# Softmax in the attention slots of a gated cross-attention block: row maximum as the exponential's bias, row sum accumulated by the exponential

### What does this kernel compute?

```python
def attention(hidden_q, hidden_kv, mask, position_bias, Wq, Wk, Wv, Wo):   # 32 x 64 rows, 32 heads of 128
    q, k, v = (hidden_q @ Wq), (hidden_kv @ Wk), (hidden_kv @ Wv)          # split into heads
    score = einsum('bqhd,bkhd->bhqk', q, k) * scale + position_bias
    score = where(mask, score, -inf)
    probs = where(mask, softmax(score), 0)
    return einsum('bhqk,bkhd->bqhd', probs, v).reshape(b, lq, h * dh) @ Wo
x = x + tanh(g_xattn) * attention(layernorm(x), ctx, mask, bias, Wq, Wk, Wv, Wo)
x = x + tanh(g_ffn) * (layernorm(x) @ weight.T + ffn_bias + lora(layernorm(x)))
```

### Which lines change?

POOL's subtraction and DVE's sum are taken out. DVE's maximum is written negated, and ACT takes the exponential in four passes of 128x64, each with its column of the maxima as bias and its column of the sums as accumulator output. ACT waits for the maximum instead of the subtraction, and for the inverse of the slot before, since it now writes the sums.

```diff
--- before.py
+++ after.py
@@ -347,8 +347,8 @@
         vo_free, v_free, ot_b, ot_sum, acc_done = sem("vo_free"), sem("v_free"), sem("ot_b"), sem("ot_sum"), sem("acc_done")
         gate_done, exp_done, var_done, pow_done, bias_done = (
             sem(f"{m}_done") for m in ("gate", "exp", "var", "pow", "bias"))
-        score_b_done, score_done, max_done, shift_done, sum_done, inv_done, rscale_done, prob_done = (
-            sem(f"{m}_done") for m in ("score_b", "score", "max", "shift", "sum", "inv", "rscale", "prob"))
+        score_b_done, score_done, max_done, inv_done, rscale_done, prob_done = (
+            sem(f"{m}_done") for m in ("score_b", "score", "max", "inv", "rscale", "prob"))
         product_in, sums_in, weights_in = ([sem(f"{m}_in{i}") for i in range(2)] for m in ("product", "sums", "weights"))
         mix_done, mix_hi, mix_lo, mix_hi_saved, mix_lo_saved = (
             sem(f"mix_{m}") for m in ("done", "hi", "lo", "hi_saved", "lo_saved"))
@@ -1030,8 +1030,12 @@
                 hi(ot[n % OT_BUFS][0][:, :], attn[:, :], ot_hi)
 
             def exps(n):
-                act.wait_ge(shift_done, n + 1)
-                hi(score[:, :, :], score[:, :, :], exp_done, ACT.Exp)
+                wait(act, inv_done, n)
+                act.wait_ge(max_done, n + 1)
+                for t in range(PB):
+                    last = act.activation(score[:, t, :], score[:, t, :], ACT.Exp, bias=row_max[:, t:t + 1],
+                                          accum_out=row_sum[:, t:t + 1])
+                last.then_inc(exp_done, 1)
 
             def turn(norm, b, t):
                 job = ("turn", norm, b, t)
@@ -1235,7 +1239,7 @@
                                                         op0=ALU.mult, op1=ALU.add)
                     last.then_inc(done, 1)
                     dve.wait_ge(done, n + 1)
-                dve.tensor_reduce(row_max[:, :], score[:, :, :], X, ALU.max).then_inc(max_done, 1)
+                dve.tensor_reduce(row_max[:, :], score[:, :, :], X, ALU.max, negate=True).then_inc(max_done, 1)
 
             def attention(n):
                 dve.wait_ge(ot_b, n + 1)
@@ -1243,8 +1247,6 @@
 
             def row_scales(n):
                 dve.wait_ge(exp_done, n + 1)
-                dve.tensor_reduce(row_sum[:, :], score[:, :, :], X, ALU.add).then_inc(sum_done, 1)
-                dve.wait_ge(sum_done, n + 1)
                 dve.reciprocal(row_inv[:, :], row_sum[:, :]).then_inc(inv_done, 1)
 
             def statistics(norm, b, pair):
@@ -1510,12 +1512,6 @@
                 pool.wait_ge(mix_hi, 2 * r + k + 1)
                 lo(t[:, :], t[:, :], mixed_hi[:, :], mix_lo)
 
-            def shift(n):
-                pool.wait_ge(max_done, n + 1)
-                pool.tensor_tensor(score[:, :, :], score[:, :, :],
-                                   row_max[:, :].unsqueeze(2).to_broadcast([P, PB, S]),
-                                   ALU.subtract).then_inc(shift_done, 1)
-
             def attention(n):
                 pool.wait_ge(ot_hi, n + 1)
                 lo(ot[n % OT_BUFS][1][:, :], attn[:, :], ot[n % OT_BUFS][0][:, :], ot_lo)
@@ -1549,7 +1545,6 @@
                     mixed_rest(n - 1, 0)
                 if sums_at(n):
                     deviations(*sums_at(n))
-                shift(n)
                 if n == 0:
                     weights_k(1)
                 else:
```

### Where does the old version spend its time?

One profiled execution on the slowest core, in us unless ns is written; L12 is line 12 of the kernel. 1 busy time (PEld: TensorE's weight loads), 2 busy tenths in 40 slices (PEclk: granted clock), 3 DMA queues, 4 the chain that ended last, 5 costly groups with the idle time before them and its releaser, 6 DMA issues.

```text
span 1723.4 us, 25737 instructions
## 1 busy us (share of the span) xinstructions
PE 1701.1 (99%) x8522; PEld 1436.2 (83%) x8522; DVE 1224.5 (71%) x2648; ACT 693.3 (40%) x1473; POOL 902.0 (52%) x1187
## 2 busy tenths in 40 slices
PE   8999999999999999999999999999999999999998
PEld 6788888888888888888888888888888888888886
DVE  5777767777676665666777777577777777777775
ACT  5545556554334442444333433233333333333331
POOL 5767767765566653654455653454534444343431
PEclk9999999999999999999999999999999999999999
DMA  7777778766677774756777776586766666666541
GB/s 278 270 258 271 260 267 288 270 244 226 211 241 240 251 235 158 257 210 236 250 248 286 274 277 237 169 319 244 267 224 242 220 228 247 224 218 242 198 142 44
DMA packets 162856, 407.95 MB, mean 237 GB/s; under 512 B 15554, under 2 KB 56642, under 8 KB 162724
## 3 DMA queue, kind: packets, MB, share of 16 engines
q1 hardware_dynamic: 162580, 406.05, 67.3%
q10 hardware_dynamic: 144, 0.26, 0.0%
HBM read 313.97 MB, written 92.27 MB: 236 GB/s over the span
## 4 chain that ended last, share of the span: by engine, by line
PE 89%; DVE 4%; issue 2%; POOL 2%; ACT 1%; DMA 1%; SPq 0%; DVEq 0%; ACTq 0%; POOLq 0%
PE vo_bank L396 12%; PE vo_bank L398 12%; PE vo_bank L397 12%; PE q_bank L396 7%; PE q_bank L398 7%; PE q_bank L397 7%; PE k_bank L397 6%; PE k_bank L398 6%; PE k_bank L396 6%; PE s_two L401 5%; PE pv_two L401 4%; PE s_two L402 2%; PE pv_two L402 2%; DVE score L1233 1%; DVE pv_two L1213 1%
## 5 line engine op out<-in xcount | busy, mean ns | idle before, releaser
L1515 POOL TENSOR_TENSOR score<-score,row_max 128x256 f32<-128x256 f32 x128 | 78.8, 616 | 553.8 <-DVE row_max L1238 553.8
L1426 POOL TENSOR_TENSOR ot_lo<-attn,ot_hi 128x512 fp32r<-128x512 f32 x128 | 165.8, 1296 | 174.9 <-ACT ot_hi L928 174.9
L1024 ACT ACTIVATE attn<-pv_two 128x512 f32<-128x512 f32 x128 | 76.6, 599 | 374.5 <-PE pv_two L402 374.4
L396 PE MATMUL q_bank<-xt_hi,wq 128*128 128x512 f32 x512 | 208.4, 407 | 0.0
L398 PE MATMUL q_bank<-xt_hi,wq 128*128 128x512 f32 x512 | 200.7, 392 | 0.0
L397 PE MATMUL q_bank<-xt_lo,wq 128*128 128x512 f32 x512 | 200.0, 391 | 0.0
L396 PE MATMUL k_bank<-ct_hi,wk 128*128 128x512 f32 x512 | 199.5, 390 | 0.3 <-DVE ct_lo L1151 0.3
L397 PE MATMUL k_bank<-ct_lo,wk 128*128 128x512 f32 x512 | 199.2, 389 | 0.0
L398 PE MATMUL k_bank<-ct_hi,wk 128*128 128x512 f32 x512 | 199.2, 389 | 0.0
L396 PE MATMUL vo_bank<-wo,ot_hi 128*128 128x512 f32 x496 | 193.1, 389 | 1.0 <-POOL ot_lo L1426 1.0
L398 PE MATMUL vo_bank<-wo,ot_lo 128*128 128x512 f32 x496 | 193.0, 389 | 0.0
(11 more groups left out here) (218 smaller groups left out, 4201.8 us busy)
## 6 DMA issues: line engine op xcount, KB each, us to landing
wq<-wq_split SPq DMA_DIRECT2D x96, 512.0 KB, 3.3
wk<-wk_split SPq DMA_DIRECT2D x96, 512.0 KB, 3.6
wo<-wo_split SPq DMA_DIRECT2D x96, 512.0 KB, 5.6
wv<-wv_mixed SPq DMA_DIRECT2D x32, 1024.0 KB, 7.8
wv<-wv_split SPq DMA_DIRECT2D x24, 1024.0 KB, 6.9
raw_bias<-in_pair_bias SPq DMA_DIRECT2D x64, 256.0 KB, 5.9
wq_split<-wq SPq DMA_DIRECT2D x32, 512.0 KB, 2.9
wk_split<-wk SPq DMA_DIRECT2D x32, 512.0 KB, 4.2
```

Of the source, the lines that this page charges most:

```text
L396: pe.matmul(to, left[0], right[0], start=first, stop=False)
L1426: pool.tensor_tensor(to, src, f32(of), ALU.subtract).then_inc(done, 1)
```

### How long did it take before?

| what | value |
|---|---|
| median of 3 runs | 1724.39 us (1724.36 to 1726.24) |
| the profiled execution | 1725.24 us, its span 1723.4 us |
| granted TensorE clock, mean of the span | 0.999 |
| busy: PE, DVE, ACT, POOL | 1701.1, 1224.5, 693.3, 902.0 us |
| busy from 50 to 432 us (382 us): PE, DVE, ACT, POOL | 379.9, 278.9, 201.6, 261.0 us |
| busy from 850 to 1270 us (420 us): PE, DVE, ACT, POOL | 418.5, 311.8, 152.0, 206.7 us |
| idle time of PE put down to "issue", all of it ahead of the scores | 6.6 us in 5 waits, the longest 3.7 us |
| idle time of PE ahead of an output projection into q_bank, put down to POOL's low part | 1.6 us in 2 waits |
| chain that ended last | PE 89%, DVE 4%, issue 2%, POOL 2%, ACT 1%, DMA 1% |

### What was expected?

TensorE was taken as the bound, busy 1701 of 1723 us. Nothing in the body, plus 0.2 to 0.6 us in the last slot and about half a microsecond back in the first were summed to about plus 0.2 us: 1724.6 us, range 1722.8 to 1727.2.

### Did it help?

The edit cost 0.54% of the run time.

The change made the kernel slower by about 9.7 us: a median of 1734.78 us (1734.39 to 1735.15, 4 runs) against 1725.07 us for the kernel before (1724.36 to 1726.24, 4 runs). The ratio is 1.0054, 95% interval 1.0042 to 1.0067.

The account below looks back on a forecast made before the run.

Parts of the forecast that it names:

- That TensorE bounds the kernel: Whole kernel: TensorE is busy 1701 of 1723 us, and the change touches none of its matmuls.
- 79 us less on POOL: Body of the kernel: taking 128 passes of 0.615 us off POOL, which already waits for TensorE, buys nothing.
- DVE's sum: Body of the kernel: taking 128 passes of 0.415 us, 53 us, off DVE, which already waits for TensorE, buys nothing.
- The cost of four passes: Exponential on ACT: 0.3 to 0.4 us a pass, 1.2 to 1.6 us for four, 0.8 to 1.2 us more than before.
- the delay of the high part in a middle slot: Middle slots: ACT's extra 0.8 to 1.2 us delays the attention's high part and POOL's low part, and is absorbed.
- the room: Middle slot: POOL's low part ends at 1025.63 us, the output projection starts at 1027.46 us, leaving 1.8 us.
- The strongest way to slower: 31 output projections: passes of 0.7 us overrun the room by 0.6 us, about 18 us, 1742 us; slower by over 0.2%: 0.10.
- The first slots: First slots, where scores wait up to 3.7 us behind the previous softmax: the shorter chain gives back about half a microsecond.
- The last slot: Last slot: exponential starts about 0.65 us earlier but takes 0.8 to 1.2 us longer, plus 0.2 to 0.6 us.
- a term set to zero: Body of the kernel: the delay in middle slots is absorbed by 1.8 us of room, so it adds nothing.

### Why was the prediction wrong?

The prediction said no change, and the kernel became 9.7 us slower (1734.78 us against 1725.07 us). The main cause: with bias and accumulator reads, the four passes of the exponential keep ACT 0.39 us longer from the high part of the last slot's attention (a slot is the work of one block and one head, 128 in all). POOL makes that tile's low part before it scales the probabilities, DVE transposes the probabilities before it makes the low part of the keys, and TensorE waits for the keys' low part at the scores. In 16 slots with matrix products and no output projection that chain had at most 0.2 us of room before; there the kernel lost 6.4 us. It lost 3.5 us more in the slots where TensorE transposes the rows of a layer norm. There the waits that the trace names are for DVE (4.2 us in 5 waits before, 6.1 us in 6 after), which comes to this work only after the same transposes of the probabilities. With the accumulator reads taken out and DVE's sum put back, the high part came on time and the kernel took 1723.6 us. With the passes untouched and POOL's two jobs swapped, the loss in the 16 slots was gone (-0.4 us) and the kernel took 1729.0 us.

- That TensorE bounds the kernel was right. That 79 us less on POOL brings nothing in its body was not: POOL's subtraction stood in the chain ahead of the exponential. With the subtraction kept and only the sum moved to ACT, the kernel took 1757.31 us. With the subtraction gone and a single pass with bias and accumulator, which leaves out three of the four maxima and sums, it took 1718.59 us against 1724.51 us before, and 3.8 us of the gain lie in the body. Of DVE's sum it was right: put back beside four passes without the reads, it stayed hidden behind POOL's low part, and the kernel took 1723.60 us.
- The cost of four passes, estimated at 1.2 to 1.6 us and 0.8 to 1.2 us more than the single one: right. Passes started every 0.33 us, 1.35 us from the first to the high part, against 0.32 us for the single one. But all of this was taken as the delay of the high part in a middle slot. There the missing subtraction gives 0.64 us back too, as the prediction saw for the last slot alone, and the high part came only 0.39 us later.
- The step that failed: the room was read at one place, the output projection that waits for POOL's low part, and taken for the room of the slot. There it was 1.83 us and became 1.45 us, and nothing waited, as forecast. That it held for the other output projections was luck, as the lines below this list show. And the low part has a second follower, which has no semaphore on it: POOL's next job, the scaling of this slot's probabilities. Its chain ends at the scores, and the shortest slots decide. Between the scores of slot 66 and of slot 67, one of the 16, TensorE has 10.05 us of work (893.35 to 903.40 us), less than elsewhere (10.04 to 10.47 us in the 16 slots, 11.45 us or more in all others from slot 5 to 123), since no output projection lies between, and the chain takes all but 0.2 us of it.
- The strongest way to slower was looked for in the right direction, a longer ACT, but priced at the wrong place: it wanted passes of 0.7 us. Passes of 0.33 us were enough.
- The first slots gave back 2.0 us and not half a microsecond. Of the five changed kernels, the four without POOL's subtraction were 1.6 to 3.2 us ahead of the kernel before by slot 4, and the one with it 0.2 us behind. These slots also hold stretches at a lower granted clock, at other places in each trace (0.59 from 48 to 52 us before, 0.66 from 36 to 40 us after; the kernel that was 3.2 us ahead had none there), so how much of it is the shorter chain stays open. TensorE's longest wait ahead of the scores there fell from 3.73 to 2.00 us, and it was 3.72 us in the kernel in which POOL still subtracts, so the shorter chain has a part in it.
- The last slot: forecast as 0.2 to 0.6 us more, and TensorE's wait for POOL's low part grew from 1.31 to 1.90 us. Right in size. The tail from slot 124 on lost 1.3 us in all, as the two slots 124 and 125 lost 0.4 us each. The row of the last slot in the kernel after:

```profile
1692.29 0.47 PE L396 MATMUL q_bank<-wo,ot_hi 128*128 128x512 f32 x1 [1.90 <-POOL ot_lo L1428]
```

The sum was thus off by a term set to zero: 9.9 us in the body. It was also added up wrongly, which matters little beside that: 0.2 to 0.6 us more and half a microsecond less make -0.3 to +0.1 us, not plus 0.2 us.

The room of 1.83 us that the prediction read belongs to one kind of output projection. In the kernel before, it was 0.84 to 0.91 us in the 15 slots 5, 9, ..., 61 and 1.1 us in every second one after them, and in slot 125 there was none (TensorE waited 0.95 us, and 1.32 us in the kernel after); slot 33, on POOL and on PE:

```profile
441.08 1.30 POOL L1426 TENSOR_TENSOR ot_lo<-attn,ot_hi 128x512 fp32r<-128x512 f32 x1 [1.05 <-ACT ot_hi L928]
...
443.28 0.39 PE L396 MATMUL vo_bank<-wo,ot_hi 128*128 128x512 f32 x1
```

A delay of 0.8 to 1.2 us, as priced, would have used up or passed the room in the 15 slots. Nothing waited there only because the delay was 0.39 us: 0.49 to 0.54 us were left.

The Trainium skill, Perfetto Trace Analysis, section Optimization Strategy, advises to find the gaps of the engine that one optimizes for and the semaphores that they wait on. The trace of the kernel before agrees in part. In six of the 16 slots there was such a gap, as in slot 79, where the scores start 0.62 us after the matmul ahead of them and 0.10 us after the keys' low part (DVE and PE):

```profile
1057.80 0.69 DVE L1151 TENSOR_TENSOR kt<-k_bank,kt 128x512 fp32r<-128x512 f32 x1
...
1057.97 0.39 PE L398 MATMUL q_bank<-wv,sums 128*128 128x512 f32 x1
1058.59 0.36 PE L401 MATMUL s_two<-kt,qt_hi 128*128 128x256 f32 x1 [0.24 <-issue]
```

In the other ten, slot 67 among them, there was none, and what counted was how near the next one was.

### What carries over to other kernels?

Where one engine is busy all the time and the others are not, a longer instruction on an idle engine is free only if every chain that passes through it in program order has room, not only those with a semaphore on its result. Look for the slot with the least work between two meetings of the chain and the busy engine, and read there how long before its use the last input is ready; a typical slot is not the one. Work taken off an idle engine is worth nothing for its busy time and something for its place in such a chain: here POOL's subtraction stood in one, and DVE's sum stood beside it. Splitting one pass into four in order to fold other engines' work into it can pay only when the longer time of the passes, here one every 0.24 us with the bias and every 0.33 us with the accumulator read as well, less what it takes out ahead of them, fits in that room.

### What did the runs show of the hardware?

- A bias from a tile in place of none makes an exponential of 128x64 last 337 ns in place of 244 ns. The Trainium skill, ScalarE: Activation LUTs, section What ACT_TABLE_LOAD costs, gives 93 ns for each such pointer operand, and the traces agree: 93 ns here, and 91 ns for a pass of 128x256 (506 ns with bias and accumulator, 415 ns with neither; the accumulator's read is a second instruction).
- An accumulator output is a second instruction of 188 ns. It overlaps its neighbours: passes of 128x64 with the bias start every 0.24 us without it (four with a span of 1.06 us) and every 0.33 us with it, so that it costs 0.09 us a pass.
- In the kernel with POOL's two jobs swapped, TensorE waited 2.31 us for POOL's low part in the last slot. Its granted clock was 1.00 ahead of that and 0.55 for the 3.7 us behind it, where matmuls were spaced 0.43 us and not 0.23 us; at about 1.8 us this nearly doubled what the wait cost. In the kernel after, a wait of 1.90 us at the same place was followed by a granted clock of 1.00.
